# Preparing sequences two ahead, scaling the sent rows on ScalarE, and putting the experts behind the fourth sequence in a fused two-layer kernel

## Chip, cores and metric

One core of one Trainium2 chip. The metric is the device time of one execution in microseconds, lower is better. The engines are TensorE (PE, with its weight loads as PEld), VectorE (DVE), ScalarE (ACT), GpSimd (POOL) and SyncE (SP), which issues most of the DMAs. Each works through its own list of instructions in order and waits on semaphores.

## The reference

Eight sequences of 256 tokens, width 256, pass two layers. Cut to what matters:

```
xn = layernorm(x)
x  = x + linear_attention(xn) * silu(int8_ffn(xn))        # layer zero, 32 heads
xn = layernorm(x)
s  = causal_softmax_attention(xn)                         # layer one, 16 heads of 16
e  = sigmoid(xn @ gate_w.T); two experts of eight per token
m  = shared_expert(xn) + sum over the two chosen of expert(xn * e)
out = x + s * silu(m)
```

Layer zero's attention output is divided by its root mean square over all 2048 columns before it is multiplied with the gate branch, so the last step of layer zero has to be complete before layer one can begin with its sequences (the first one is prepared earlier).

## The kernel before

Float32 products are made as three products of a high and a low part each. Layer zero (`linear_attention`) is 64 steps (`STEPS`), two of whose outputs per step are projected back by `back(t, s, pair, u)` into PSUM bank 5 and added to `acc` by DVE's `accumulate`. `sum_squares` then adds up the squares over the columns, one matmul a tile.

Layer one (`layer_one`) writes every engine's order out by hand. Its attention has 64 steps (`STEPS1`), eight (`TWOS`) for each sequence `b`; step `g` handles two heads. A step goes round the engines: PE makes the scores (`scores(g)`, L2036 and L2038), DVE takes their maxima (`maxima(g)`, L1592 and L1593), ACT the exponentials (`exps(g)`, L1867 and L1869), PE turns them (`turns(g)`, L2047), DVE copies them to SBUF (`copy_turns(g)`, L1600) and PE multiplies them with the values every second step (`product`, L2064). `ahead(g)` says which scores follow `turns(g)` on PE: the next step's during sequence 0, the step after next later on.

During sequence 0, at step `m`, the later sequence `p = m + 1` is prepared: DVE makes layer zero's branch (`layer0_branch`, into the single buffer `oS`), POOL adds it to `x` (`add_branch`, L1395), DVE takes mean and variance (`moments`), POOL the root (`power`, L1399) and the centred rows (`centre`, L1406, into the single buffer `xn`), PE turns them (`turn_x`, L1980), ACT and DVE split them (`high_x`, `low_x`), PE projects the values. In the same loop POOL splits one of five staged pieces of expert weights behind each sequence (`split_staged`, L1384), whose high part ACT has made (`high_staged`).

The router's choice is made on DVE in sequence 1. Then POOL scales 32 tiles of rows and sends each by an indirect DMA (`send_rows`, L1443 and L1446) to DRAM, sorted by expert, and between them spreads reciprocal sums and values (`spread_sums`, L1431, and `spread_values`). PE waits for the sums of a sequence in `turn_sums(b)` (L2155), in step 1 of the next one. Behind sequence `CUT - 1` stand the experts: 28 pairs of tiles (`experts()`). After them the remaining sequences' attention runs, and in it, at the steps `SUMMED[q]`, the expert outputs of sequence `q` are fetched back (`fetch_parts`, POOL's indirect DMAs, L1455), paired (L1462), summed by DVE, gated by ACT and DVE and added by POOL into the output.

Of the kernel before, what the change touches and what calls it, by code (L numbers as in the profile page):

```python
# [26 lines left out]
P = 128  # L27
# [36 lines left out]
def slopes():  # L64
    base = 1.0 / 2.0 ** (8.0 / HEADS0)
    factor = 1.0 - 0 / (32 - 1 + 1e-05) + 1e-05
    return [base ** (h + 1.0) * factor for h in range(HEADS0)]

# [238 lines left out]
def linear_attention(nc, bank, ident, identb, ones, xn1, xn_hi, xn_lo, decay, acc, ssq, x, g16, mv, rstd,  # L307
# [9 lines left out]
    with ExitStack() as ctx:  # L317
# [94 lines left out]

        def rows(h):

            return slice(h * D0, (h + 1) * D0)
# [200 lines left out]
        def _(dve):  # L616
# [34 lines left out]
            def accumulate(t, s, u):  # L651
                dve.wait_ge(out_done, 2 * t + u + 1)

                wait(dve, acc_done, 2 * t + u - 1)
                m = GT * (s // 2) + 2 * u
                part = acc[:, m:m + 2, :].rearrange("p t n -> p (t n)")
                dve.tensor_tensor(part, bank[5][:], part, ALU.add).then_inc(acc_done, 1)  # L657
# [83 lines left out]
            def first_squares():  # L741

                dve.wait_ge(squares_summed, BT)
                dve.tensor_scalar(ms_first[:], bank[1][:, 0:BT], 1.0 / (HEADS0 * D0), 1e-5, ALU.mult, ALU.add)\
                    .then_inc(ms_first_done, 1)
# [87 lines left out]
        def _(pe):  # L833
# [100 lines left out]
            def sum_squares(m0, m1):  # L934

                pe.wait_ge(ssq_added, STEPS - BODY + 2 * ((m1 + GT - 1) // GT))
                for m in range(m0, m1):
                    pe.matmul(bank[1][:, m:m + 1], ssq[:, m * P:(m + 1) * P], ones[:], start=True, stop=True)\
# [19 lines left out]

            def back(t, s, pair, u):
# [3 lines left out]
                wait(pe, acc_done, 2 * t + u)  # L963
                for m in range(2):
                    toks = slice((2 * u + m) * P, (2 * u + m + 1) * P)
                    for a, b in ((gated_hi, wo_hi), (gated_hi, wo_lo), (gated_lo, wo_hi)):
                        last = pe.matmul(bank[5][:, m * HID:(m + 1) * HID], a[:, s % 2, toks], b[i][:],  # L967
# [58 lines left out]
ORDER = [8 * k + i for k in range(HEADS1 // 8) for i in (0, 2, 4, 6, 1, 3, 5, 7)]  # L1026

# [12 lines left out]
CUT = 5  # L1040
AT = TWOS * CUT
SUMMED = [AT + 3 + 5 * q // 2 for q in range(BATCHES)]


def ahead(g):
# [7 lines left out]
    return [g + 2]  # L1053

# [11 lines left out]
def layer_one(nc, bank, two, x, xn, acc, g16, mv, rstd, ident, identb, ones, wqkv, wqkv_in, cleared, rows_d, parts_d,  # L1066
# [105 lines left out]
    scale = sb("scale", [P, 2, TILES], F32)  # L1172
    owner = sb("owner", [P, ROUTED], F32)
# [48 lines left out]
    rows_out = [sem(f"rows_out{i}") for i in range(4)]  # L1222
# [65 lines left out]
    def _(sp):  # L1288
# [17 lines left out]
        def load_rows(j):  # L1306
            if j == 0:
                sp.wait_ge(wv_split, 1)
                sp.wait_ge(wqkv_split, 1)
                for r in range(4):  # L1310
                    sp.wait_ge(rows_out[r], 16 * (2 * TILES // 4))
# [38 lines left out]
    def _(pool):  # L1350
# [83 lines left out]
        def send_rows(u):  # L1434


            c, t, r = u % 2, u // 2, u % 4
            if u == 0:
                pool.wait_ge(route, LINKS)
                pool.wait_ge(raw_split, len(STAGED))  # L1440
# [5 lines left out]
            pool.indirect_dma_start(rows_d, bass.IndirectOffsetOnAxis(ap=at_i[:, c, t:t + 1], axis=0),  # L1446
                                    xs[:, r], None).then_inc(rows_out[r], 16)
# [29 lines left out]
        split_values()  # L1477
        tables()
# [11 lines left out]
        sent = 0  # L1490
        for b in range(1, CUT):
            spread_sums(b - 1, 1)
            spread_values(b + 1)
            if b > 1:
                for u in range(5):
                    send_rows(sent)
                    sent += 1
            spread_sums(b, 0)
            for u in range(5 if b > 1 else 2):
                send_rows(sent)  # L1500
                sent += 1
# [4 lines left out]
        for q in range(BATCHES):  # L1506
            pair_parts(q)
            if q:
                add(q - 1)
                if q + 1 < BATCHES:  # L1510
                    fetch_parts(q + 1)
            for b, f, after in ((CUT, 0, 0), (CUT, 1, 2), (CUT + 1, 0, 3), (CUT + 1, 1, 5), (CUT + 2, 0, 6)):
                if q == after:
                    spread_sums(b, f)
# [771 lines left out]
```

## Time and profile before

| what | value |
|---|---|
| median of 3 runs | 1166.56 us (1165.53 to 1168.57) |
| the profiled execution's own time | 1167.72 us |
| its span, first to last instruction | 1165.7 us |
| PE, DVE, ACT, POOL busy | 88%, 59%, 47%, 39% of the span |
| mean granted TensorE clock | 0.918 of full speed |

The busy share is an average over very different stages: layer zero ends near 695 us, sequence 0 of layer one near 834 us, the sequences 1 to 4 near 956 us, the experts near 1055 us, and the sequences 5 to 7 fill the rest. The granted clock is in parts of full speed (2.4 GHz); 0.5 is the lower of the two levels (1.2 GHz), and a mean between is a stretch that has both.

### The profile page before, as it was taken

How to read it: one execution, taken by the hardware profiler on the slowest of the kernel's cores; microseconds unless marked ns; L12 is line 12 of the kernel's file. 1: busy time of each engine (PE TensorE's matmuls, PEld its weight loads, DVE VectorE, ACT ScalarE, POOL GpSimd, SP SyncE). 2: the span in 40 equal slices, each digit the busy share in tenths (PEclk: the TensorE clock that was granted, in tenths of full speed). 3: DMA queues.
4: the chain of work that ended last, by engine and by line, in shares of the span. 5: the costliest groups of instructions: out<-in, count | busy, mean ns of one | idle time of the engine just before them, and what ended most of it. 6: DMA issues, size and time to landing. Idle time of an engine off the chain costs nothing. (4 is left out here: it accounts for less than half of the span.)

```text
span 1165.7 us, 22948 instructions
## 1 busy us (share of the span) xinstructions
PE 1021.9 (88%) x7985; PEld 851.3 (73%) x7985; DVE 685.3 (59%) x1595; ACT 542.1 (47%) x1284; POOL 454.0 (39%) x452
## 2 busy tenths in 40 slices
PE   5999999999999999999999975434688978998874
PEld 4888888888888888888888865323566658886652
DVE  7857656566566666666576553223576644556764
ACT  7545545455555455455554421212345433555452
POOL 7324323233342243243243244454128781004671
PEclk9999999999999999999999965656799888999878
DMA  6301001001001001010000001010001113543330
GB/s 231 151 1 46 2 1 46 0 0 45 0 0 45 0 0 45 0 45 0 0 1 1 1 12 62 28 40 1 1 10 46 42 42 110 163 138 107 101 100 19
DMA packets 29019, 49.05 MB, mean 42 GB/s; under 512 B 3277, under 2 KB 23757, under 8 KB 28877
## 3 DMA queue, kind: packets, MB, share of 16 engines
q1 hardware_dynamic: 25883, 39.81, 10.2%
q0 software_dynamic: 3072, 8.39, 2.2%
q8 instruction: 39, 0.64, 0.2%
q14 instruction: 25, 0.20, 0.1%
HBM read 34.43 MB, written 18.87 MB: 46 GB/s over the span
## 5 line engine op out<-in xcount | busy, mean ns | idle before, releaser
L462 POOL TENSOR_TENSOR gated_lo<-gated,gated_hi 128x512 fp32r<-128x512 f32 x64 | 82.9, 1295 | 359.5 <-ACT gated_hi L567 359.5
L648 DVE SCALAR_TENSOR_TENSOR gated<-th,two 128x512 f32<-128x512 f32 x64 | 44.0, 687 | 129.7 <-ACT sq L572 125.3
L657 DVE TENSOR_TENSOR acc<-bank,acc 128x512 f32<-128x512 f32 x128 | 88.3, 690 | 47.2 <-PE bank L967 47.1
L841 PE MATMUL bank<-xn_hi,w_hi 128*128 128x512 f32 x254 | 106.7, 420 | 0.9 <-ACT q L522 0.9
L628 DVE TENSOR_TENSOR aw<-two,decay 128x256 f32<-128x256 f32 x256 | 106.4, 416 | 0.0
L841 PE MATMUL bank<-xn_lo,w_hi 128*128 128x512 f32 x254 | 100.1, 394 | 0.0
L841 PE MATMUL bank<-xn_hi,w_lo 128*128 128x512 f32 x254 | 99.4, 391 | 0.0
L930 PE MATMUL two<-aw,v 128*64 128x256 f32 (+1 forms) x1024 | 98.6, 335 | 0.0
L1867 ACT ACTIVATE prob<-two,nmax 128x256 f32<-128x256 f32 x128 | 60.8, 475 | 78.4 <-DVE nmax L1593 78.2
L635 DVE TENSOR_TENSOR q_lo<-q,q_hi 128x512 fp32r<-128x512 f32 x64 | 52.2, 816 | 64.9 <-ACT q_hi L526 64.7
L2047 PE MATMUL two<-ident,prob 128*128 128x128 f32 x384 | 61.5, 302 | 30.7 <-ACT prob L1869 23.2
L1600 DVE COPY probT<-two 128x768 f32<-128x768 f32 x64 | 60.4, 944 | 41.3 <-PE two L2047 41.1
L930 PEld LDWEIGHTS two<-aw,v 128*64 128x64 f32 x1024 | 64.1, 138 | 27.4 <-issue 0.9
L470 POOL TENSOR_TENSOR ssq<-ssq,sq 128x512 f32<-128x512 f32 x64 | 83.4, 1303 | 0.0
L967 PE MATMUL bank<-wo_hi,gated_hi 128*128 128x256 f32 x256 | 74.4, 291 | 5.0 <-DVE acc L657 4.7
L2047 PEld LDWEIGHTS two<-ident,prob 128*128 128x128 f32 x384 | 48.1, 155 | 41.6 <-ACT prob L1869 31.0
L911 PE MATMUL two<-q_hi,k_hi 64*128 64x256 f32 (+1 forms) x512 | 74.6, 287 | 0.0
L967 PE MATMUL bank<-wo_hi,gated_lo 128*128 128x256 f32 x256 | 72.8, 284 | 0.0
L967 PE MATMUL bank<-wo_lo,gated_hi 128*128 128x256 f32 x256 | 72.7, 284 | 0.0
L629 DVE TENSOR_TENSOR aw<-two,decay 128x128 f32<-128x128 f32 x256 | 72.0, 281 | 0.0
L911 PE MATMUL two<-q_hi,k_lo 64*128 64x256 f32 (+1 forms) x512 | 71.5, 274 | 0.0
L911 PE MATMUL two<-q_lo,k_hi 64*128 64x256 f32 (+1 forms) x512 | 71.4, 274 | 0.0
(271 smaller groups left out, 2975.0 us busy)
## 6 DMA issues: line engine op xcount, KB each, us to landing
w_stage<-in_w SPq DMA_DIRECT2D x16, 640.5 KB, 4.9
parts<-ys SPq DMA_DIRECT2D x28, 256.0 KB, 2.1
wqkv<-rows SPq DMA_DIRECT2D x20, 256.0 KB, 2.9
raw<-in_w SPq DMA_DIRECT2D x4, 768.0 KB, 4.5
x<-in_x SPq DMA_DIRECT2D x4, 512.0 KB, 6.0
yg<-parts SPq DMA_DIRECT2D x8, 256.0 KB, 2.7
out<-xo SPq DMA_DIRECT2D x8, 256.0 KB, 2.2
wqkv<-in_wqkv SPq DMA_DIRECT2D x1, 776.0 KB, 9.6
```

Source lines behind the costliest of these rows:

```text
L462: pool.tensor_tensor(gated_lo[:, s % 2, :], gated[:], gated_hi[:, s % 2, :].bitcast(F32), ALU.subtract).then_inc(gated_split, 1)
L470: pool.tensor_tensor(ssq[:, g * GROUP:(g + 1) * GROUP], ssq[:, g * GROUP:(g + 1) * GROUP], sq[:], ALU.add).then_inc(ssq_added, 1)
L628: dve.tensor_tensor(aw[:, j, 0:2 * P], bank[SCORE[j]][:, 0:2 * P], decay[:, head, :], ALU.mult)
L629: dve.tensor_tensor(aw[:, j, 2 * P:3 * P], bank[SCORE[j]][:, 2 * P:3 * P], decay[:, head, 0:P], ALU.mult).then_inc(decayed, 1)
L657: dve.tensor_tensor(part, bank[5][:], part, ALU.add).then_inc(acc_done, 1)
L841: last = pe.matmul(out, a[:, i, c, cols], b[:, c, toks], start=(c == 0 and a is w_hi and b is xn_hi), stop=(c == CH - 1 and a is w_lo))
L911: part = pe.matmul(bank[SCORE[2 * b + h]][:, o:o + n], a[rows(h), keys:keys + P], m[rows(h), queries], start=(a is k_hi and m is q_hi), st ...
L930: last = pe.matmul(out, v[:, s // 2 % 2, 2 * b + tile, s % 2, r], cols, start=(tile == 0), stop=(tile == 1))
L967: last = pe.matmul(bank[5][:, m * HID:(m + 1) * HID], a[:, s % 2, toks], b[i][:], start=(a is gated_hi and b is wo_hi), stop=(a is gated_lo))
L1600: dve.tensor_copy(probT[:, r:r + 2, :], turn_banks()[:, :, 0:3 * P]).then_inc(turn_copied, 1)
L1867: act.activation(prob[:, r, 0:2 * P], s[:, i, 0:2 * P], ACT.Exp, bias=nmax[:, n, 1:2], accum_out=sums[:, 1, h:h + 1])
L2047: last = pe.transpose(bank[6 + i][:, to * P:(to + 1) * P], prob[:, 2 * (g % 2) + i, block * P:(block + 1) * P], ident[:])
```

## The change

Line numbers in the text are those of the kernel before.

- Layer one's sequences are prepared two ahead: at step `m` of sequence 0 DVE makes the branch and moments of sequence `m + 3`, and POOL adds sequence `b + 1`'s branch and takes its root behind the centring of sequence `b`. Branch and moments of sequence 2 stand ahead of the first maxima.
- The five staged pieces are split elsewhere (`STAGED_AT`): two in the steps 3 and 5 of sequence 0, three in sequence 1; on POOL they stand behind the whole preparation.
- ACT scales the rows that are sent (`scale_rows`, two in each step of sequences 2 and 3, a new operand `shift` from DVE), POOL only issues the DMAs. `xs` has eight slots instead of four, and shares its memory with `ys` and `th`, so the first `tanh` waits until all rows have landed.
- `CUT` is 4 instead of 5, with new `SUMMED` steps, a new POOL order, and `turn_sums` and `project_out` one expert pair later.
- DVE's queries and ACT's keys of the next sequence stand one step behind PE's projection of them.
- At the end of layer zero the outputs go to two PSUM banks in turn, ten matmuls without use (`fill`) stand between the last two steps' outputs and seven behind the first `turn_x`, and each sum of squares has 32 columns instead of one.

```diff
@@ layer zero
+        def at_end(t):
+            return isinstance(t, int) and t >= STEPS - 3
+        def out_bank(t, u):
+            return bank[0 if u and at_end(t) else 5]
...
-                wait(pe, acc_done, 2 * t + u)
+                wait(pe, acc_done, 2 * t + u - (at_end(t) and 2 * t + u > 2 * STEPS - 6))
...
+            fill(10)
             for u in range(2):
                 back(STEPS - 1, BODY - 1, PAIRS - 1, u)
@@ layer one
+STAGED_AT = [(0, 3), (0, 5), (1, 2), (1, 4), (1, 6)]
-CUT = 5
+CUT = 4
-SUMMED = [AT + 3 + 5 * q // 2 for q in range(BATCHES)]
+SUMMED = [AT + after for after in (4, 8, 11, 15, 18, 22, 27, 30)]
+def later(b):
+    return (6, 7) if b == 0 else (4, 6) if b == 1 else (3, 5)
...
-    xs = sb("xs", [P, 4, HID], F32)
-    ys = sb("ys", [P, 3, BT, HID], F32)
-    th = sb("th1", [P, 2, BT, P], F32)
+    xs = sb("xs", [P, 12, HID], F32)
+    ys = xs[:, 0:6].rearrange("p (r t) n -> p r t n", t=BT)
+    th = xs[:, 8:10].rearrange("p r (t n) -> p r t n", t=BT)
@@ POOL, send_rows and the order
-            wait(pool, rows_out[r], 16 * (u // 4))
-            pool.tensor_scalar(xs[:, r], x[:, t], mv[:, t, 0:1], scale[:, c, t:t + 1], ALU.subtract, ALU.mult)\
-                .then_inc(scaled, 1)
             pool.wait_ge(scaled, u + 1)
...
         for b in range(2, BATCHES):
-            add_branch(b)
-            power(b)
             centre(b)
+            if b + 1 < BATCHES:
+                add_branch(b + 1)
+                power(b + 1)
             if b == 3:
                 spread_values(1)
-            if b - 2 < len(STAGED):
-                split_staged(b - 2)
         spread_sums(0, 0)
+        split_staged(0)
+        split_staged(1)
+        spread_sums(0, 1)
+        spread_values(2)
+        split_staged(2)
+        spread_sums(1, 0)
+        split_staged(3)
+        split_staged(4)
+        for b in range(2, CUT):
             spread_sums(b - 1, 1)
             spread_values(b + 1)
+            for u in range(8):
+                send_rows(16 * (b - 2) + u)
             spread_sums(b, 0)
+            for u in range(8, 16):
+                send_rows(16 * (b - 2) + u)
@@ DVE
+        layer0_branch(2)
         values(0)
+        moments(2)
         maxima(0)
...
                 if b == 0 and p < BATCHES:
+                    if p + 2 < BATCHES:
+                        layer0_branch(p + 2)
                     low_x(p)
-                    if p + 1 < BATCHES:
-                        layer0_branch(p + 1)
...
-                    if p + 1 < BATCHES:
-                        moments(p + 1)
+                    if p + 2 < BATCHES:
+                        moments(p + 2)
@@ ACT
+        def scale_rows(u):
+            c, t, r = u % 2, u // 2, u % 8
+            if u == 0:
+                act.wait_ge(route, LINKS + 2)
+                act.wait_ge(raw_split, len(STAGED))
+            wait(act, rows_out[r], 16 * (u // 8))
+            act.activation(xs[:, u % 8], x[:, t], ACT.Identity, bias=shift[:, c, t:t + 1], scale=scale[:, c, t:t + 1])\
+                .then_inc(scaled, 1)
...
+            if i == 0:
+                for r in range(8):
+                    act.wait_ge(rows_out[r], 16 * (2 * TILES // 8))
@@ the end, POOL (extract)
+        add(5)
+        fetch_parts(7)
+        spread_sums(6, 1)
+        pair_parts(6)
```

DVE in sequence 0 of layer one, before: behind the copy of step 0's turned tiles come the low part of the next sequence, the branch of the one after it (`oS`), the maxima, a value copy and the moments (`stats`, `mv`, `var`).

```order
L1600 COPY probT<-two 128x768
L1571 TENSOR_TENSOR xl<-bank,xh 128x2x256
L1554 SCALAR_TENSOR_TENSOR oS<-acc,rms,g 128x256 x2
L1592 TENSOR_REDUCE nmax<-two 128x2
L1593 TENSOR_REDUCE nmax<-two 128x2
L1586 COPY acc<-two 128x256
L1561 BN_STATS stats<-x 128x6 x2
L1564 BN_AGGR mv<-stats 128x2 x2
L1566 TENSOR_SCALAR var<-mv 128x2
```

The same place now:

```order
L1653 COPY probT<-two2 128x768
L1607 SCALAR_TENSOR_TENSOR oS<-acc,rms,g16 128x256 x2
L1624 TENSOR_TENSOR xl<-bank0,xh 128x2x256
L1645 TENSOR_REDUCE nmax<-two0 128x2
L1646 TENSOR_REDUCE nmax<-two0 128x2
L1639 COPY acc<-two1 128x256
L1614 BN_STATS stats1<-x 128x6 x2
L1617 BN_AGGR mv1<-stats1 128x2 x2
L1619 TENSOR_SCALAR var1<-mv1 128x2
```

The branch has moved ahead of the low part and belongs to a sequence one further on.

POOL in sequence 0, before, where one sequence follows another (add, root, centre, and then a staged piece):

```order
L1395 TENSOR_TENSOR x<-x,oS 128x512
L1399 TENSOR_TENSOR rstd<-var,half 128x2
L1406 TENSOR_SCALAR xn<-x,mv,rstd 128x256 x2
L1384 TENSOR_TENSOR w_lo<-raw,w_hi 128x512 x3
L1395 TENSOR_TENSOR x<-x,oS 128x512
```

Now:

```order
L1439 TENSOR_SCALAR xn1<-x,mv1,rstd1 128x256 x2
L1428 TENSOR_TENSOR x<-x,oS 128x512
L1432 TENSOR_TENSOR rstd1<-var1,half1 128x2
L1439 TENSOR_SCALAR xn1<-x,mv1,rstd1 128x256 x2
L1428 TENSOR_TENSOR x<-x,oS 128x512
```

The staged piece is gone from between the sequences, and the centring of a sequence stands ahead of the adding and the root of the next one.

POOL in sequence 2, before: reciprocal sums, the values of sequence 3, and the rows that are scaled and sent one after the other.

```order
L1431 TENSOR_TENSOR rsum<-rinv,one 128x128 x2
L1417 TENSOR_TENSOR vm<-acc,bv 128x8x16 x4
L1443 TENSOR_SCALAR xs<-x,mv,scale 128x256
L1446 DMA rows<-xs,at_i 5120x256
L1443 TENSOR_SCALAR xs<-x,mv,scale 128x256
L1446 DMA rows<-xs,at_i 5120x256
```

POOL at the same place now:

```order
L1464 TENSOR_TENSOR rsum<-rinv,one 128x128 x2
L1450 TENSOR_TENSOR vm<-acc,bv 128x8x16 x4
L1475 DMA rows<-xs,at_i 5120x256 x8
L1464 TENSOR_TENSOR rsum<-rinv,one 128x128 x2
L1475 DMA rows<-xs,at_i 5120x256 x8
```

The scaling has left POOL; eight sends stand in each half of a sequence instead of five. ACT has it now, behind each step's four exponentials:

```order
L1945 ACTIVATE xs<-x,shift,scale 128x256 x2
L1927 ACTIVATE prob,sums<-two,nmax 128x256
L1929 ACTIVATE prob,sums<-two,nmax 128x128
L1927 ACTIVATE prob,sums<-two,nmax 128x256
L1929 ACTIVATE prob,sums<-two,nmax 128x128
L1945 ACTIVATE xs<-x,shift,scale 128x256 x2
```

## Rows read from the trace of the kernel before

**Rows 1.** The page's 40 slices of the span, TensorE busy and granted clock

```profile
PE   5999999999999999999999975434688978998874
...
PEclk9999999999999999999999965656799888999878
```

**Rows 2.** Windows: us, busy PE, PEld, DVE, ACT, POOL (counts), clock, DMA share, GB/s

```profile
718.96:827.85 108.89, 54.66 (x284) 42.76 (x285) 32.86 (x78) 25.64 (x89) 45.97 (x48) 0.60 0.06 19
...
833.83:870.02 36.19, 28.42 (x245) 20.56 (x246) 28.34 (x106) 15.19 (x68) 8.07 (x12) 0.91 0.02 8
870.02:894.87 24.85, 24.20 (x230) 18.09 (x229) 18.40 (x32) 14.88 (x67) 20.26 (x23) 1.00 0.11 38
894.87:927.08 32.21, 28.94 (x230) 20.94 (x229) 18.67 (x32) 14.87 (x67) 26.16 (x29) 0.84 0.12 42
927.08:955.63 28.55, 24.42 (x204) 17.59 (x203) 16.66 (x29) 13.26 (x59) 24.26 (x27) 0.88 0.12 43
955.63:1055.36 99.73, 89.57 (x695) 83.10 (x695) 48.48 (x110) 49.16 (x113) 9.82 (x13) 0.97 0.42 130
...
1055.36:1150.80 95.44, 76.34 (x608) 54.75 (x607) 68.51 (x109) 46.22 (x199) 56.09 (x61) 0.82 0.29 89
```

**Rows 3.** Timeline of one step of sequence 0: start, us, what

```profile
756.49 4.13 POOL L1384 TENSOR_TENSOR w_lo<-raw,w_hi 128x256 fp32r<-128x256 f32 x6 [8.00 <-ACT w_hi L1824]
760.57 1.26 POOL L1395 TENSOR_TENSOR x<-x,oS 128x512 f32<-128x512 f32 x1
...
764.08 2.43 POOL L1406 TENSOR_SCALAR xn<-x,mv,rstd 128x256 f32<-128x256 f32 x2 [0.18 <-POOL rstd L1399]
...
766.57 1.12 PE L1980 MATMUL bank<-ident,xn 128*128 128x128 f32 x4 [11.06 <-POOL xn L1406]
...
767.61 1.65 PE L2036 MATMUL two<-kT,qm 32*128 32x256 f32 x8
...
768.35 0.69 DVE L1571 TENSOR_TENSOR xl<-bank,xh 128x512 fp32r<-128x512 f32 x1 [4.38 <-ACT xh L1828]
768.96 0.87 DVE L1554 SCALAR_TENSOR_TENSOR oS<-acc,rms,g 128x256 f32<-128x256 f32 x2
...
769.84 0.69 DVE L1592 TENSOR_REDUCE nmax<-two 128x2 f32<-128x512 f32 x1
...
770.89 0.47 ACT L1867 ACTIVATE prob<-two,nmax 128x256 f32<-128x256 f32 x1 [2.58 <-DVE nmax L1593]
...
772.67 0.88 PE L2047 MATMUL two<-ident,prob 128*128 128x128 f32 x6 [0.29 <-ACT prob L1869]
```

**Rows 4.** Timelines of DVE and of POOL near 1093 us

```profile
1092.98 2.07 DVE L1734 SCALAR_TENSOR_TENSOR gy<-thy,yg 128x512 f32<-128x512 f32 x1
...
1093.24 1.25 POOL L1462 TENSOR_TENSOR yg<-yg 128x512 f32<-128x512 f32 x1
```

**Rows 5.** The page's group of DVE's copies of the turned tiles

```profile
L1600 DVE COPY probT<-two 128x768 f32<-128x768 f32 x64 | 60.4, 944 | 41.3 <-PE two L2047 41.1
```

**Rows 6.** Timeline of POOL's sends and fetches, and of a wait of PE

```profile
874.74 1.22 POOL L1443 TENSOR_SCALAR xs<-x,mv,scale 128x256 f32<-128x256 f32 x1
876.24 1.08 POOL L1446 DMA_INDIRECT rows<-xs,at_i  x1 [0.28 <-POOL xs L1443]
...
901.62 0.76 POOL L1431 TENSOR_TENSOR rsum<-rinv,one 128x128 f32<-128x128 f32 x2
902.34 1.69 POOL L1417 TENSOR_TENSOR vm<-acc,bv 128x128 f32<-128x128 f32 x4
...
1059.25 0.95 POOL L1455 DMA_INDIRECT yg<-parts,at_i  x1 [0.30 <-issue]
...
964.90 1.11 PE L2155 MATMUL bank<-ident,rsum 128*128 128x128 f32 x4 [4.93 <-POOL rsum L1431]
```

**Rows 7.** Who PE waited for from 1055 to 1159 us: total, times, longest

```profile
PE two L2047 <- ACT prob L1869: 15.1, 6, 5.1
```

**Rows 8.** Timeline of PE's last outputs of layer zero

```profile
686.88 0.55 PE L967 MATMUL bank<-wo_hi,gated_hi 128*128 128x256 f32 x1 [0.88 <-DVE acc L657]
```

More of the change, by code:

```diff
@@ L957, in linear, with fill @@
                 last.then_inc(linear_done, 1)
+            def fill(n):
+                for _ in range(n):
+                    pe.matmul(bank[2][:], identb[:], wb[:].rearrange("p c n -> p (c n)"), start=True, stop=True)
             def back(t, s, pair, u):
@@ L1221, in layer_one @@
     scaled = sem("scaled")
-    rows_out = [sem(f"rows_out{i}") for i in range(4)]
+    rows_out = [sem(f"rows_out{i}") for i in range(8)]
     gx_in = [sem(f"gx_in{i}") for i in range(3)]
@@ L1505, in _ @@
         fetch_parts(1)
[L1506 to L1514, printed above, removed]
-                    if f and b + 2 < BATCHES:
-                        spread_values(b + 2)
-        spread_sums(BATCHES - 1, 1)
-        add(BATCHES - 1)
+        pair_parts(0)
+        spread_sums(4, 0)
+        add(0)
+        fetch_parts(2)
+        pair_parts(1)
+        spread_sums(4, 1)
+        spread_values(6)
+        add(1)
+        fetch_parts(3)
+        pair_parts(2)
+        add(2)
+        fetch_parts(4)
+        spread_sums(5, 0)
+        pair_parts(3)
+        spread_sums(5, 1)
+        spread_values(7)
+        add(3)
+        fetch_parts(5)
+        pair_parts(4)
+        add(4)
+        fetch_parts(6)
+        spread_sums(6, 0)
+        pair_parts(5)
+        add(5)
+        fetch_parts(7)
+        spread_sums(6, 1)
+        pair_parts(6)
+        add(6)
+        spread_sums(7, 0)
+        pair_parts(7)
+        spread_sums(7, 1)
+        add(7)
     @block.vector
@@ L1723, in router_tiles @@
             dve.tensor_scalar(owner_i[:], owner[:], float(EXPERTS - 1), None, ALU.min).then_inc(route, 1)
+            for c in range(2):
+                last = dve.scalar_tensor_tensor(shift[:, c], mv[:, :, 0], -1.0, scale[:, c], ALU.mult, ALU.mult)
+            last.then_inc(route, 1)
         def sum_parts(q):
@@ L1886, in tanh @@
         def tanh(i):
+            if i == 0:
+                for r in range(8):
+                    act.wait_ge(rows_out[r], 16 * (2 * TILES // 8))
             act.wait_ge(up_done, i + 1)
@@ L1954, in _ @@
                 if b + 1 < BATCHES:
-                    if m == (6 if b == 0 else 4):
+                    if b and m == later(b)[0] + 1:
                         keys(b + 1, 0)
-                    if m == (7 if b == 0 else 5):
+                    if m == later(b)[1] + 1:
                         keys(b + 1, 1)
+                if b and m == 0 and later(b - 1)[1] == TWOS - 1:
+                    keys(b, 1)
+                if (b, m) in STAGED_AT:
+                    high_staged(STAGED_AT.index((b, m)))
+                if 2 <= b < CUT:
+                    for u in range(2):
+                        scale_rows(16 * (b - 2) + 2 * m + u)
                 for q in range(BATCHES):
@@ L1969, in three, with fill @@
             return pe.matmul(out, a_lo, b_hi, start=False, stop=last)
+        def fill(n):
+            for _ in range(n):
+                pe.matmul(bank[5][:].rearrange("p (i n) -> p i n", i=4), identb[:],
+                          identb[:].rearrange("p (o n) -> p o n", o=1).to_broadcast([P, 4, P]), start=True, stop=True)
         def turn_x(b):
@@ L2189, in _ @@
         turn_x(0)
+        fill(7)
         pe.wait_ge(ms_done, 1)
```

68 lines of the change are left out of this document (32 added, 36 removed).

## The prediction

> **What bounds the kernel now.** I read the 40 slices first, then stage by stage. In the slices [rows 1] TensorE is at nine tenths up to slice 24 (layer zero), drops to 3 to 6 tenths for the five slices in which sequence 0 of layer one runs, at granted clocks of five to seven tenths, and comes back later with dips. Layer zero is bound by PE and the change hardly touches it. So I cut layer one at the starts of the turns of step 0, 7, 8, 16, 24, 32, 39, 40 and 63 [rows 2]. Seven steps of sequence 0 take 108.89 us, 15.6 each, of which PE is busy for 7.8 and DVE and ACT for less, POOL for 6.6: nobody is full, so it is a chain. Sequence 2 takes 24.85 us with PE busy for 24.20 at the full clock: that is what PE alone needs, 3.11 a step. Sequence 3 does the same work in 32.21 and seven steps of sequence 4 in 28.55 (4.08 a step), with POOL busy for 26.16 and 24.26. The last 23 steps take 95.44, 4.15 each, clock 0.82.
>
> The timeline of one step of sequence 0 [rows 3] shows the chain. POOL splits a piece (756.49, 4.13 us), only then adds the branch (760.57), DVE's moments follow, POOL's root and centring (764.08 to 766.51), PE's turning, the low part on DVE (768.35), the maxima (769.84), the exponentials (770.89) and the turns at 772.67; behind those ACT makes the next piece's high part, for which POOL waited 8.00 us. One link after the other, though only the part from the turning on concerns this step's attention.
>
> **Sequence 0.** Three things leave the chain: the piece on POOL, its high part on ACT, and add, moments, root and centring, which are done a step earlier. Two loops stay. POOL's own: adding starts at 760.57 and centring ends at 766.51 [rows 3], 5.94 us. The attention's, counted from the start of a step's turns: at the full clock turns 0.9 [rows 3], `turn_x` half of the 1.12 at the low clock, scores about half of 1.65 plus the masks, so scores end near 2.8. DVE copies (0.94 [rows 5]) to 1.8, makes the branch (0.87) to 2.7, the low part (0.69) to 3.4, the maxima (from 769.84 to 770.89, 1.05) to 4.5, and exponentials take 1.78 until the turns (770.89 to 772.67): 6.2 us a step. At the low clock PE alone needs the 7.8 above, and with the product's step, which alternates, the chain waits for it: about 8.3.
>
> One thing speaks against 6.2 even at the full clock. POOL centres the next sequence from the end of `turn_x`, at 1.5 to 3.95, and DVE's branch, with two inputs in SBUF, wants to run from 1.8. A DVE operation with two SBUF inputs next to a POOL operation took 2.07 us and ended 0.56 after POOL's at 1094.49 ended [rows 4]: it stood still until POOL was through. Then the branch ends near 4.85, the low part at 5.5, the maxima at 6.6 and the step at 8.3. I take 8.2 for either clock: 7 x 8.2 = 57.4 instead of 108.9, **-51.5**. Bounds: 6.2 (43.4, 14 us less) and 9.2 (64.4, 7 us more).
>
> The Trainium skill (SBUF — State Buffer, section "SBUF: two separate sides") says that VectorE with two SBUF inputs and GpSimd take a shared port pair as an exclusive lock, and that the loser blocks fully. That is a rule against this change, since it overlaps exactly such operations that the chain kept apart before; the two rows above agree with it. By the lock the step is 8.3, without it 6.2, a difference of 14 us in the sum.
>
> In front of step 0 the branch of sequence 2 (0.87), its addition on POOL (1.26) and its moments (estimated at 1.3 of the 2.25 us that moments and root take between 761.83 and 764.08) now stand ahead of the first maxima, less what overlaps the value copy: **+3.2**. At the end of layer zero PE waits 0.88 us for DVE's addition before a group of outputs [rows 8], and before each of the last three; the two banks remove 2.6. The ten `fill` matmuls have no row of their kind; they cost between nothing (they stand where PE may wait for POOL's low part anyway) and 5.5, ten times the 0.55 of the first output matmul [rows 8]. They lie nearer to the first, so I take 1.6: **-1.0**. The seven others stand under POOL's root of the sums and the wider sums of squares under their weight loads; both I cost at 0, and at 1 us together if that cover is gone.
>
> **Sequence 1** keeps its 36.19: DVE's router sets it [rows 2]. It gains three high parts on ACT (15.19 of 36.19 busy) and 10 us of splitting on POOL (8.07 busy), so both have room. The queries no longer make DVE wait for PE. I put 0, with -4 and +4 as bounds.
>
> **Sequences 2 and 3.** Before, a row costs POOL 1.22 for scaling, a gap of 0.28 and 1.08 for the send, 2.6 us in all [rows 6]. Without the scaling a send is 1.08 plus the gap of 0.30 that the fetches show [rows 6] at most, so 1.25 to 1.38, and 16 of them with the sums (0.76 twice) and the values (1.69) [rows 6] are 23 to 25 us per sequence. That is just under PE's 24.85. The last pair of sends ends, by this count, just before `turn_sums` wants the sums; waits like that at 964.90 [rows 6], and the low clock behind them (0.84 and 0.88 in sequences 3 and 4 [rows 2]), should be gone. ACT gets two operations a step, at 0.47 each [rows 3] 0.94; with 14.88 busy over eight steps it comes to 2.8 of 3.11. What is queued behind `scale_rows` on ACT are the exponentials of the next step, which run a step ahead of PE, so a short wait for a slot is covered. I take 25.5 for sequence 2 (+0.65) and 22.5 for seven steps of sequence 3. The latter replace 32.21 + 28.55 = 60.76, since one sequence less stands ahead of the experts: **-38.3**. Bounds -2 and +6.
>
> **Experts.** From the last turns before to the first behind them 99.73 us [rows 2], in it PE's wait of 4.93 for POOL's sums at 964.90 [rows 6]. POOL is no longer late and `turn_sums` stands one pair later: **-4.9**. New is the first `tanh`'s wait for all rows; the last sends end while PE does the first two pairs, so I put 0, and 5 if not.
>
> **The last part** has 31 steps instead of 23. PE alone would need 31 x 3.11 = 96.4; the pace of before would give 31 x 4.15 = 128.7. Before, PE waited six times for exponentials, 15.1 us [rows 7], because DVE stood behind POOL's pairing with 8 outputs in 24 steps; now they have 32 steps, about 13 us for each, against POOL's 7.7 (four fetches at 1.25 [rows 6], one pairing of 1.25 [rows 4], an addition of 1.26 [rows 3]). But fetch 7 stands ahead of the sums of sequence 6 that PE wants in step 25, and the output 4 at step 18 is close. I allow three stalls of 2.5 us, each with 1.5 lost to a lower clock behind it, as in sequence 3: 96.4 + 12 = 108.5. **+13.1**; bounds -12 and +20. The end behind step 63 is unchanged.
>
> **Sum.** 3.2 - 1.0 - 51.5 + 0.65 - 38.3 - 4.9 + 13.1 = -78.75. The profiled execution took 1167.72, which gives 1089.0; it was 1.16 above the median of the runs, so 1087.8, rounded to **1088**.
>
> **Rivals.**
> 1. *The lock does not bite in sequence 0* (DVE gets in ahead of the centring, or PE stays so close behind that they never meet). Then 6.2 a step: 1088 - 14 = 1074. For it: at the low clock the branch starts before the centring. Against it: rows 4. Chance 0.13.
> 2. *The last part keeps its pace.* DVE, busy for 68.5 of 95.4 us there, still stands behind POOL, the clock falls each time, and 31 steps take 128.7: 1088 + 20 = 1108. For it: the pairings are still ordered ahead of sums on POOL. Against it: less work per step on both. Chance 0.13.
> 3. *Preparing ahead does not unhook the chain*: `oS` and `xn` are single buffers, so the centring waits for the turning and the adding for the centring. If the 5.94 of POOL's loop comes in series with the turning, the low part and the rest (6.2) again, a step is 12.2 and the time 1088 + 28 = 1116. Against it: the loop waits only for `turn_x`, which comes early in a step. Chance 0.07.
> 4. *The other side: slower than before.* ACT works in order, and each `scale_rows` may wait for a slot that POOL has yet to send and the DMA to empty. If that wait shows at each of 32 rows, the exponentials and so PE stop with it. To bring back the 79 us it would take 2.5 us a row, about what a row cost POOL before; it begins where a send needs over 1.55 us (half a step), against 1.25 to 1.38. Chance 0.02.
> 5. *Nothing that can be told from no change*: gains of sequence 0 given back whole. 0.01.
>
> **How the numbers follow.** The forecast (each stage near its value) has 0.64. Its own terms' bounds, not all on one side at once, make 1074 to 1104. The range of 1070 to 1110 takes in rivals 1 and 2 and leaves out 3 to 5 and the outer ends, under 2 in 10. A measurement of this kernel tells about 0.3% (3.5 us) from no change. Slower is rival 4 and a part of the unknown, 0.03; same 0.01; faster 0.96.
>
> **What would show it.** Seven steps of sequence 0 in 50 to 62 us, with the branch on DVE at up to 3 us when POOL centres beside it; 0.87 throughout would be rival 1. Sequence 2 and 3 near 25 us with PE at nine tenths and no wait for the sums over 1 us. Turns to turns across the experts near 95. The last 31 steps at 3.5 us, with a wait of PE for the sums of sequence 6. The prediction is wrong if sequence 0's steps take over 9.5 us, if ACT waits for slots, or if the last part stays above 4 us a step.

## The result, and the profile after

The changed kernel takes 1081.48 us (median of 4 runs, 1079.77 to 1082.77) against 1166.05 us for the kernel before beside it: a ratio of 0.927, with a 95% interval of 0.925 to 0.930. Forecast was 1088, in a range of 1070 to 1110. The profiled execution took 1081.98 us, with a span of 1080.2.

From here on line numbers are those of the kernel shown. The page of the kernel after, its slices:

```profile
PE   4999999999999999999999999568688989998885
...
PEclk9999999999999999999999999878899999999987
```

Against [rows 1] the hole behind layer zero is two slices long, with a third at six tenths near step 7, instead of five, and its clock is at seven to eight tenths instead of five to seven. The windows by stage, cut at DVE's copies of the turned tiles of steps 0, 7, 8, 16, 24, 31, 32 and 63 (us, busy PE, PEld, DVE, ACT, POOL, clock, DMA share, GB/s):

```profile
716.29:762.93 46.64, 39.86 (x284) 31.71 (x282) 31.24 (x71) 21.89 (x86) 35.93 (x37) 0.82 0.06 18
762.93:771.55 8.62, 6.09 (x40) 5.44 (x40) 4.06 (x8) 3.81 (x17) 0.77 (x3) 0.80 0.30 94
771.55:809.00 37.45, 29.05 (x255) 21.20 (x255) 29.58 (x110) 17.25 (x64) 11.98 (x15) 0.86 0.04 12
809.00:835.25 26.25, 23.34 (x222) 17.36 (x220) 18.55 (x33) 22.28 (x84) 17.20 (x23) 1.00 0.19 67
835.25:859.39 24.14, 22.51 (x202) 16.45 (x202) 15.61 (x26) 18.89 (x73) 16.37 (x22) 0.93 0.22 77
859.39:955.00 95.61, 87.87 (x698) 81.48 (x700) 49.21 (x112) 51.19 (x117) 6.43 (x11) 1.00 0.44 138
955.00:1063.94 108.94, 93.64 (x834) 68.39 (x830) 82.31 (x140) 61.39 (x265) 59.74 (x69) 0.94 0.26 78
```

The first line answers to the first of [rows 2]: the same 284 matmuls, 39.86 us busy at a clock of 0.82 instead of 54.66 at 0.60, in 46.64 us instead of 108.89. PE is now busy for 85% of that stretch. What it waited for there before is gone: from the copy of step 0 to that of step 7 it waited six times for the rows that POOL centres, 52.9 us in all (total, times, longest):

```profile
PE bank L1980 <- POOL xn L1406: 52.9, 6, 11.1
```

In the kernel after its longest waits there are 3.5 us in four for exponentials and 3.1 in four for the low part of x. The fourth and fifth answer to sequences 2 and 3: POOL's 26.16 of 32.21 us in sequence 3 has become 16.37 of 24.14 in seven of its steps. The last has 31 steps, those of before 23.

Layer zero's end was forecast at almost nothing and shortened by 6.8 us. Three windows from the same point of both kernels, first before, then after:

```profile
672.12:678.66 6.54, 4.74 (x54) 4.03 (x54) 4.60 (x14) 1.75 (x3) 2.91 (x3) 1.00 0.00 0
678.66:684.35 5.69, 5.69 (x39) 4.58 (x37) 3.41 (x10) 0.00 (x0) 2.35 (x3) 0.62 0.00 0
684.35:695.27 10.92, 8.00 (x34) 7.12 (x32) 4.10 (x7) 1.23 (x2) 2.50 (x3) 0.50 0.01 2
```

```profile
671.69:676.21 4.52, 4.52 (x54) 3.99 (x54) 3.49 (x12) 1.75 (x3) 0.89 (x1) 1.00 0.00 0
676.21:679.90 3.69, 3.69 (x39) 3.19 (x37) 2.37 (x6) 0.00 (x0) 2.62 (x4) 1.00 0.00 0
679.90:688.49 8.59, 6.30 (x43) 4.81 (x43) 7.36 (x15) 1.25 (x3) 4.37 (x5) 1.00 0.01 2
```

In the first line before, PE is idle for 1.80 of 6.54 us. It is one wait, which I had not listed, and the clock stands at 0.62 and 0.50 behind it; after, there is no wait there and the clock stays full. PE before, then PE after:

```profile
677.87 0.35 PE L967 MATMUL bank<-wo_hi,gated_hi 128*128 128x256 f32 x1 [1.80 <-DVE acc L657]
```

```profile
681.66 2.11 PE L977 MATMUL two<-wb,identb 128*128 128x512 bf16 x9
...
685.58 0.39 PE L990 MATMUL bank<-wo_hi,gated_hi 128*128 128x256 f32 x1 [1.81 <-POOL gated_lo L474]
```

The filling matmuls take 2.11 us and end before POOL's low part is there, so they cost nothing.

One step of sequence 0 in the kernel after, without PE's projections (start, us, what):

```profile
741.78 1.54 PE L2129 MATMUL two<-ident,prob 128*128 128x128 f32 x6 [0.66 <-ACT prob L1929]
...
743.36 0.96 DVE L1653 COPY probT<-two 128x768 f32<-128x768 f32 x1 [0.19 <-PE two L2129]
...
744.24 1.11 DVE L1607 SCALAR_TENSOR_TENSOR oS<-acc,rms,g 128x256 f32<-128x256 f32 x2
744.28 2.67 POOL L1439 TENSOR_SCALAR xn<-x,mv,rstd 128x256 f32<-128x256 f32 x2 [0.31 <-PE bank L2062]
...
745.27 0.68 DVE L1624 TENSOR_TENSOR xl<-bank,xh 128x512 fp32r<-128x512 f32 x1
...
746.92 1.27 POOL L1428 TENSOR_TENSOR x<-x,oS 128x512 f32<-128x512 f32 x1
```

The branch starts 0.04 us ahead of the centring and runs beside it. By the argument from [rows 4] its second half might have stood still until 746.95; it is done at 745.35, 0.24 us over its undisturbed 0.87. Elsewhere in the stage it starts 0.37 us behind the centring (724.44 against 724.07) and still takes 0.87. This is one profile: six kernels with the same code from step 0 to 7, this one among them, took 44.0 to 47.1 us there, the fastest at a clock of 0.95 and this one at 0.82.

### The profile page after: what moved, and what is told of

Same layout as the page of the kernel before. It is cut to its first block and busy times, and to the rows that moved or that the text cites. A ratio compares the mean times of both kernels' runs of the same rounds, so it can differ in the third digit from the quotient of the medians.

```text
span 1080.2 us, 22988 instructions
## 1 busy us (share of the span) xinstructions
PE 991.1 (92%) x8001; PEld 828.8 (77%) x8002; DVE 683.4 (63%) x1597; ACT 557.4 (52%) x1316; POOL 414.1 (38%) x420
## 5 line engine op out<-in xcount | busy, mean ns | idle before, releaser
L534 ACT ACTIVATE q<-bank 128x512 f32<-128x512 f32 x64 | 38.4, 600 | 65.8 <-PE bank L854 64.4
```

## The experiments

All but the last are the kernel after with one or two edits. Times are medians, with the ratio to the kernel before beside it and its 95% interval; that kernel's median was 1166.8 in two of the comparisons and 1167.5 in the first. The table gives stages of each profiled execution, in us: when DVE starts layer one's first operation, the mean squares of layer zero's output (`ms`; the expectations call this point the first moments), from there to the copy of step 0, then from copy to copy of the steps named. "24 to E" ends where the turns stand ahead of the experts (31 after, 39 before), "E" is the step across them, "to 63" the rest, "end" what follows copy 63.

| kernel | `ms` | to 0 | 0-7 | 7-8 | 8-16 | 16-24 | 24 to E | E | to 63 | end |
|---|---|---|---|---|---|---|---|---|---|---|
| before | 695.31 | 25.23 | 108.42 | 5.78 | 36.45 | 24.84 | 60.51 | 99.96 | 95.32 | 13.88 |
| after | 688.50 | 27.79 | 46.64 | 8.62 | 37.45 | 26.25 | 24.14 | 95.61 | 108.94 | 16.26 |
| one ahead | 689.60 | 25.45 | 68.50 | 8.62 | 37.04 | 26.26 | 24.51 | 95.08 | 108.90 | 15.84 |
| staged in 0 | 690.37 | 28.74 | 90.32 | 8.62 | 37.04 | 26.29 | 28.38 | 97.32 | 104.63 | 14.19 |
| both | 688.70 | 24.05 | 108.21 | 8.64 | 37.54 | 26.25 | 24.11 | 98.28 | 105.57 | 16.45 |
| POOL scales | 690.13 | 27.80 | 46.65 | 8.62 | 37.45 | 25.01 | 42.93 | 115.10 | 104.52 | 14.19 |
| cut at 5 | 689.44 | 28.66 | 44.01 | 8.64 | 37.58 | 26.23 | 50.59 | 92.46 | 96.74 | 15.55 |
| no fill | 690.25 | 28.74 | 44.03 | 7.56 | 38.18 | 26.23 | 23.23 | 97.22 | 104.18 | 14.18 |
| one bank | 693.34 | 28.20 | 44.85 | 9.77 | 37.99 | 26.23 | 23.22 | 97.16 | 104.14 | 14.20 |
| tail as before | 694.31 | 28.29 | 47.10 | 8.63 | 37.52 | 26.23 | 24.09 | 98.28 | 105.60 | 16.45 |
| same step | 688.38 | 27.81 | 46.92 | 5.77 | 36.66 | 26.22 | 24.10 | 98.31 | 105.51 | 16.42 |
| branch late | 690.33 | 27.64 | 44.69 | 10.15 | 37.56 | 26.24 | 24.08 | 98.41 | 105.54 | 16.46 |
| same step, late | 689.42 | 28.52 | 45.42 | 5.78 | 41.81 | 26.24 | 23.21 | 97.00 | 104.19 | 14.21 |

Kernels whose code in a stage is the same scatter there: 44.0 to 47.1 in "0-7", 7.6 to 10.2 in "7-8", 36.7 to 38.2 (and 41.8 once) in "8-16", and up to 5 in the last three columns. A single profile settles no difference smaller than that. The profiled execution without the fill took 1075.54 us, 7 under its kernel's median.

**The preparation one ahead again.** In sequence 0 DVE's branch and moments and POOL's addition and root serve the next sequence again, and the branch stands behind the low part, as before. POOL's order, then DVE's branch (the moments move likewise):

```diff
+            add_branch(b)
+            power(b)
             centre(b)
-            if b + 1 < BATCHES:
-                add_branch(b + 1)
-                power(b + 1)
...
-                    if p + 2 < BATCHES:
-                        layer0_branch(p + 2)
                     low_x(p)
+                    if p + 1 < BATCHES:
+                        layer0_branch(p + 1)
```

> The changed kernel with the preparation of a sequence one step ahead again (order of branch, moments, add, root and centring as before), everything else as changed. Theory A: the two-ahead order is what took the chain apart. Then add, moments, root, centring, turning, split, maxima, exponentials stand in one chain again, without the staged piece: about 12 us a step for steps 1 to 6 against 6.7, less the 2.5 us in front of step 0: 1081 + 30 = about 1111 us. Rival: the staged pieces were the larger part of the chain and one ahead is enough: under 1090 us.

Measured: 1101.94 us, 0.943 (0.940 to 0.946), between the two and nearer to the first. The seven steps take 68.5 us, 9.8 each, 22 us more than after. A step of it:

```profile
747.04 0.87 DVE L1604 SCALAR_TENSOR_TENSOR oS<-acc,rms,g 128x256 f32<-128x256 f32 x2
...
748.00 1.27 POOL L1428 TENSOR_TENSOR x<-x,oS 128x512 f32<-128x512 f32 x1 [3.40 <-DVE oS L1604]
...
750.89 0.72 POOL L1432 TENSOR_TENSOR rstd<-var,half 128x2 f32<-128x2 f32 x1 [1.62 <-DVE var L1616]
...
751.79 2.42 POOL L1439 TENSOR_SCALAR xn<-x,mv,rstd 128x256 f32<-128x256 f32 x2 [0.18 <-POOL rstd L1432]
...
756.66 0.87 DVE L1604 SCALAR_TENSOR_TENSOR oS<-acc,rms,g 128x256 f32<-128x256 f32 x2
```

Branch, addition, moments, root, centring, turning, high and low part stand one behind the other, and the next branch comes at 756.66, 9.6 us on.

**The staged pieces in sequence 0 again.** POOL splits each behind a centring:

```diff
-STAGED_AT = [(0, 3), (0, 5), (1, 2), (1, 4), (1, 6)]
+STAGED_AT = [(0, 1), (0, 2), (0, 3), (0, 4), (0, 5)]
...
+            if b - 2 < len(STAGED):
+                split_staged(b - 2)
```

> The changed kernel with all five staged pieces split inside sequence 0 again, one behind each sequence on POOL and in steps 1 to 5 on ACT; preparation stays two ahead. Theory A: POOL's loop becomes add, moments, root, centring and piece, 5.9 + 3.7 = 9.6 us, and binds five steps at about 10 instead of 6.7: +13 to +17 us, less up to 3 us in sequence 1: about 1095 us. Rival: a piece fits where POOL waits, since the loop has one sequence of slack: under 1086 us.

Measured: 1126.98 us, 0.965 (0.962 to 0.967). Both totals expected were far too low: the seven steps alone take 44 us more, not 13 to 17. Its timeline:

```profile
763.59 1.50 ACT L1881 ACTIVATE w_hi<-raw 128x1536 fp32r<-128x1536 f32 x1
765.17 3.70 POOL L1417 TENSOR_TENSOR w_lo<-raw,w_hi 128x512 fp32r<-128x512 f32 x3 [6.52 <-ACT w_hi L1881]
768.85 2.43 POOL L1439 TENSOR_SCALAR xn<-x,mv,rstd 128x256 f32<-128x256 f32 x2
...
771.34 1.11 PE L2059 MATMUL bank<-ident,xn 128*128 128x128 f32 x4 [6.90 <-POOL xn L1439]
...
772.49 0.60 ACT L1885 ACTIVATE xh<-bank 128x512 fp32r<-128x512 f32 x1 [7.40 <-PE bank L2059]
...
775.35 0.68 DVE L1621 TENSOR_TENSOR xl<-bank,xh 128x512 fp32r<-128x512 f32 x1
...
777.00 0.47 ACT L1924 ACTIVATE prob<-two,nmax 128x256 f32<-128x256 f32 x1 [3.91 <-DVE nmax L1643]
```

I had added the piece's time on POOL. But its high part is queued on ACT behind the step's exponentials; those wait for the maxima, those stand behind the low part, and that waits for the turning of what POOL centres only behind the previous piece. With the piece the whole step is one ring again, nearly 16 us (the high part of x at 756.55 and again at 772.49), although the branch is still made two ahead.

**Both.** The two edits together:

> After with both parts of sequence 0 undone: the branch, addition, moments and root one ahead, and the staged pieces split in sequence 0's steps, as before. Seven steps took 46.64 us with both parts, 68.50 with only the first undone (+21.9) and 90.32 with only the second undone (+43.7). Theory A (both lie on the same ring of engines, in series): the costs add up, 46.6 + 21.9 + 43.7 = 112 us, near the 108.42 of the kernel before, and the total is about 1082 + 62 = 1144 us. Rival (two rings of their own, of which the longer sets the pace): the seven steps stay near 90 to 95 us and the total near 1130.

Measured: 1139.56 us, 0.977 (0.974 to 0.980). The seven steps take 108.21 us, those of the kernel before 108.42. So these two parts are the whole gain of sequence 0, 22 and 44 us taken alone and 61.6 together, near their sum: one ring, not two of their own.

**POOL scales the sent rows again.**

```diff
+            pool.tensor_scalar(xs[:, r], x[:, t], mv[:, t, 0:1], scale[:, c, t:t + 1], ALU.subtract, ALU.mult)
...
             pool.indirect_dma_start(rows_d, ...)
...
-                    for u in range(2):
-                        scale_rows(16 * (b - 2) + 2 * m + u)
```

> The changed kernel with the rows scaled on POOL again (eight slots kept). Theory A: 16 rows at 2.6 us and 3.2 us of sums and values make 45 us per sequence on POOL against 26 now, and the sums come late: +30 to +38 us, about 1115 us. Rival: PE waits for POOL only at the sums, so that only the excess over the slack shows, and the first tanh's wait takes the rest: about 1095 us.

Measured: 1114.34 us, 0.955 (0.952 to 0.958), as expected. Sequence 2 is even shorter by it (25.01 us, where every kernel with the scaling on ACT took 26.2 to 26.3, so the scaling costs some 1.2 us there): the debt falls due in sequence 3 and across the experts. The longest of PE's waits, and the windows of the stages "24 to E" and "E":

```profile
PE bank L2239 <- POOL rsum L1464: 36.0, 2, 18.5
```

```profile
835.66:878.59 42.93, 24.53 (x202) 17.99 (x202) 15.77 (x27) 12.51 (x58) 37.65 (x38) 0.72 0.13 46
878.59:993.69 115.10, 90.75 (x698) 83.89 (x700) 49.22 (x112) 49.73 (x114) 22.27 (x25) 0.91 0.38 119
```

Two waits of 18 us for sums that stand behind the sends on POOL, which is busy for 37.65 of 42.93 us.

**The experts behind the fifth sequence again.** `CUT = 5`, with `SUMMED` and POOL's order of before for the last part (not shown); the rows are still sent in sequences 2 and 3.

```diff
-CUT = 4
+CUT = 5
-SUMMED = [AT + after for after in (4, 8, 11, 15, 18, 22, 27, 30)]
+SUMMED = [AT + 3 + 5 * q // 2 for q in range(BATCHES)]
```

> The changed kernel with the experts behind the fifth sequence again, with the order of the outputs on POOL as before; rows are sent in sequences 2 and 3 only. Theory A: in the last part PE waits for DVE and DVE for POOL's pairing, so 23 steps take about 95 us as before, and sequence 4, now without sends, 25: 120 against 109, so about 1092 us. Rival: the place of the experts does not matter and the last part runs at 3.5 us a step either way: 1079 to 1084 us.

Measured: 1091.51 us, 0.935 (0.932 to 0.938), as expected. The 23 steps behind the experts take 96.74 us, 4.2 each, where 31 take 108.94, 3.5 each. PE's waits for exponentials behind the experts, here and in the kernel after:

```profile
PE two L2112 <- ACT prob L1912: 14.5, 5, 5.1
```

```profile
PE two L2129 <- ACT prob L1929: 10.9, 10, 1.8
```

The long waits of [rows 7] are back with the cut at five; with 31 steps there are ten short ones. The edit takes the place of the experts and the order behind them together, so it doesn't say how much is due to either.

**Layer zero's tail: no filling matmuls, one bank, and both.** The first leaves the fills out, the second has one bank, the third leaves out `fill(10)` and has one bank:

```diff
-            fill(10)
...
-        fill(7)
```

```diff
-            return isinstance(t, int) and t >= STEPS - 3
+            return False
```

> The changed kernel without the ten and the seven matmuls without use; two banks stay. The end of layer zero came 6.8 us earlier than before where I had 1.0. Theory A: the two banks did it, by taking away a wait of 1.8 us behind which the granted clock fell to half; without the fill PE idles 4 us for POOL's low part and the clock may fall there for the last outputs only: 0 to +2 us, 1081 to 1084 us. Rival: the fill keeps the clock up and is most of the 6.8: +3 to +5 us, 1085 to 1087 us.

> The changed kernel with all of layer zero's outputs in one bank again; the fill stays. Theory A: the wait of 1.8 us and the falling clock come back: +4 to +6 us, about 1086 us. Rival: the fill is what holds the clock, one bank costs only the three waits of 0.9 us: +1 to +2.6 us, about 1083 us.

> After without the ten filling matmuls at the end of layer zero and with one bank again for its last outputs. Alone, either edit left the total within 1.5 us of after, though layer one's first moments came 1.75 and 4.8 us later. Theory A (both are worth what the start of the moments shows, and something later gives a part back by chance of clock): the moments start at about 695 instead of 688.5, as in the kernel before, and the total is 1085 to 1089. Rival (the layer-zero tail is worth nothing in the total): 1080 to 1083, and the later stages get shorter by as much as the moments start later.

Measured: 1082.91 (0.929, 0.927 to 0.931), 1080.87 (0.928, 0.925 to 0.930) and 1087.68 us (0.932, 0.929 to 0.934). `ms` starts 1.8, 4.8 and 5.8 us later than after. The first and the third came out as theory A had it. The second has theory A's start and neither's total. Of the 4.8 its total shows nothing: from step 31 to the end it reads 215.5 us against 220.8 in the kernel after, in code that the edit does not touch, and I can't say by which mechanism. Both together cost 5 us by the ratios, each of which has a margin of nearly 3, and the intervals touch. So the tail's worth in the total is likelier near 5 than near 0, and is not settled.

**Queries and keys of sequence 1 in the step of their projection.** In the kernel after they stand a step later, and PE waited at step 7:

```profile
763.80 0.98 DVE L1631 TENSOR_SCALAR qm<-bank,par,bqm 128x256 f32<-128x256 f32 x2
...
765.46 0.92 PE L2118 MATMUL two<-kT,qm 32*128 32x256 f32 x8 [2.56 <-DVE qm L1631]
```

```diff
-                if b + 1 < BATCHES:
+                if b and b + 1 < BATCHES:
                     if m == later(b)[0] + 1:
                         queries(b + 1, 0)
...
+                if b == 0 and m >= 6:
+                    queries(1, m - 6)
...
+                if b == 0 and m >= 6:
+                    keys(1, m - 6)
```

> The changed kernel with the queries and keys of sequence 1 made in the step of their projection, as before; later sequences keep the new order. PE waited 2.56 us for them before the scores of step 8. Theory A: that wait goes and 2 to 3 us of the 2.8 that step 7 has become longer: about 1079 us. Rival: DVE then waits for PE's projection instead and the maxima come later: 1081 to 1083 us.

Measured: 1078.00 us, 0.923 (0.921 to 0.926), the fastest of all. Step 7 takes 5.77 us instead of 8.62, as expected; the interval just reaches that of the kernel after.

**The branch behind the maxima**, alone and with the edit above:

```diff
-                        layer0_branch(p + 2)
                     low_x(p)
...
                     maxima(k)
+                if b == 0 and p + 2 < BATCHES:
+                    layer0_branch(p + 2)
```

> The changed kernel with the branch of the sequence two ahead made behind the maxima on DVE instead of ahead of the low part. It leaves the path of the step (0.87 us, five times) and meets POOL at another time. Theory A: 3 to 4 us less, about 1078 us. Rival: POOL's adding then waits for the branch, and moments, root and centring bind the step: 1081 to 1086 us.

> The queries and keys of sequence 1 in the step of their projection (which alone gave 1078.0), and the branch of layer zero behind the maxima of each step instead of ahead of them (which alone shortened steps 0 to 7 from 46.6 to 44.7 us but lengthened step 7 from 8.6 to 10.2). Theory A (the late branch only lost because the step 7 to 8 waited for the queries): 0 to 7 near 44.8, 7 to 8 near 5.8, total about 1076. Rival (a step is a ring, and what is put later in it comes back): 0 to 7 near 46.6 and the total 1078 to 1080.

Measured: 1082.81 (0.928, 0.926 to 0.930) and 1078.24 us (0.926, 0.923 to 0.928). Alone it reads 44.69 us in the steps instead of 46.64 and 10.15 in step 7 instead of 8.62; both lie within the scatter of kernels with the same code there. Its total is the rival's, and as the rival had it the centring now mostly waits for POOL's own root and not for PE (6.03 us from one centring to the next); but that this costs anything is not shown. With the queries in place step 7 takes 5.78 us, as with the queries alone (5.77), and the total is no better than theirs. Its profile shows how little one profile says here: the stretch from step 8 to 16, whose code is the same in both, with the same 255 matmuls, first in the combined kernel and then in the one with the queries alone:

```profile
769.14:811.00 41.86, 34.84 (x255) 25.07 (x255) 28.74 (x110) 19.01 (x72) 12.84 (x17) 0.76 0.04 10
```

```profile
768.88:805.54 36.66, 29.09 (x255) 21.21 (x255) 28.59 (x110) 18.86 (x72) 12.85 (x17) 0.91 0.04 12
```

Both have a wait of 4.7 us for DVE in it, where the router's operations stand, and one of 1.66 us further on. Behind the first both clocks fall to 0.50. Behind the second only that of the combined kernel does. From there to the end of the stretch, the same 92 matmuls:

```profile
796.35:811.00 14.65, 14.65 (x92) 10.73 (x92) 8.57 (x18) 6.92 (x28) 6.53 (x8) 0.65 0.01 1
```

```profile
794.91:805.54 10.63, 10.06 (x92) 7.66 (x92) 8.43 (x18) 6.77 (x28) 6.54 (x8) 1.00 0.01 2
```

That is 4.0 of the 5.2 us between them.

**The port by itself.** A kernel of its own, executed once, whose output is only a copy of its input. DVE makes 8 operations with two SBUF inputs (the branch's form, 128x256), alone, beside POOL's `tensor_scalar` (the centring's form, 128x256) and beside POOL's `tensor_tensor` (the addition's and pairing's form, 128x512), then 8 with one input in PSUM beside each.

> No part of the layers, the output is the input: a measurement of what VectorE and GpSimd cost each other. Eight DVE operations of the branch's form (two SBUF inputs, 128x256) alone, eight POOL operations of the centring's form and four of the adding's form (128x512) alone, then DVE's beside each, then DVE's with one PSUM input beside each. Theory A (the term in the prediction: DVE stands still until POOL is through, for a centring): DVE's operations beside the centring's form take over 1.2 us each or POOL's grow by as much. Theory B, from the changed kernel's trace (branch 0.87 to 1.12, centring 2.43 to 2.89): beside the centring's form both grow by less than a third, and only beside the adding's form, which has two SBUF inputs, do they exclude each other. With a PSUM input nothing grows in either.

DVE's timeline, then POOL's (start, us; x8 or x4 operations in the sum):

```profile
8.91 3.25 DVE L47 SCALAR_TENSOR_TENSOR vout<-a,mv,g 128x256 f32<-128x256 f32 x8 [3.18 <-DMA x<-in_x]
26.93 4.15 DVE L47 SCALAR_TENSOR_TENSOR vout<-a,mv,g 128x256 f32<-128x256 f32 x8 [14.77 <-POOL pout L86]
37.12 7.90 DVE L47 SCALAR_TENSOR_TENSOR vout<-a,mv,g 128x256 f32<-128x256 f32 x8 [6.04 <-POOL pout L81]
44.95 2.73 DVE L52 TENSOR_TENSOR vout<-bank,a 128x256 f32<-128x256 f32 x8
```

```profile
12.38 9.63 POOL L81 TENSOR_SCALAR pout<-x,mv 128x256 f32<-128x256 f32 x8 [11.94 <-DVE vout L47]
21.98 4.92 POOL L86 TENSOR_TENSOR pout<-x,a 128x512 f32<-128x512 f32 x4
26.88 10.20 POOL L81 TENSOR_SCALAR pout<-x,mv 128x256 f32<-128x256 f32 x8
37.06 4.91 POOL L86 TENSOR_TENSOR pout<-x,a 128x512 f32<-128x512 f32 x4
```

Beside `tensor_tensor` DVE takes 7.90 us, nearly its own 3.25 and POOL's 4.91 one after the other. Nearly all of it is in the first operation, which starts 0.06 us behind POOL's first and ends only behind POOL's fourth (at 41.97):

```profile
37.12 5.13 DVE L47 SCALAR_TENSOR_TENSOR vout<-a,mv,g 128x256 f32<-128x256 f32 x1 [6.04 <-POOL pout L81]
```

So DVE is not let in between POOL's operations either. Beside `tensor_scalar` it takes 4.15, and POOL loses 0.57. The standstill that [rows 4] showed is real, but it comes with the one form of POOL and not with the other. The two differ in width (512 and 256 columns) as well as in their inputs (two tensors, or one with two values per partition); which of these decides is not shown. The form with a PSUM input takes 2.73 us beside the one and 2.74 beside the other, with POOL at the times it has alone; DVE's time alone was not taken for it.

## Why the prediction was right, and where it was not

The spans differ by 85.5 us where the sum said 78.75. The total came this near partly by luck: two terms were too small by 16 us together, and the others gave 9 of them back. By its terms:

- **In front of step 0**: +2.6, forecast +3.2. Undoing it (one ahead, and both) gives back 2.3 and 3.7.
- **End of layer zero**: -6.8, forecast -1.0. The step that failed is the count of waits: I took the four of 0.88 us from [rows 8] and overlooked the one of 1.80 ahead of them, and with it that a second bank removes not only the idle time but the slower clock that stood behind it (0.62 and 0.50 against 1.00). The tail experiment brings back 5.8 us at that point and some 5, not settled, in the total.
- **Seven steps of sequence 0**: -61.8, forecast -51.5. The mechanism, loops unhooked by both moves, was right: undone together they bring back 108.2. What failed is "it stood still until POOL was through", carried from a `tensor_tensor` of POOL [rows 4] to a `tensor_scalar`. The rival without the lock (6.2 a step) was nearer: 6.7 a step, with the branch at 0.87 to 1.12 us. The port kernel shows why. By the Trainium skill (SBUF — State Buffer, section "SBUF: two separate sides") the lock holds against any GpSimd operation that reads SBUF, and the centring reads SBUF; here 8 operations beside such a one took 4.15 us instead of 3.25, and only beside POOL's `tensor_tensor` did they queue (7.90). The measurement decides. The forecast also held that at the low clock a step would take about 8.3 in any case; the clock was 0.82, not 0.60, and PE was busy for 5.7 us a step, not 7.8. What clock was missing is most of the rest: at 0.95 the same stage took 44.0 (cut at 5), and the sum had 43.4 for the full clock.
- **How the 61.8 divides** I had not worked out, and in the experiments I got it wrong: the place of the pieces is the larger part (44 us alone, against 22 for the preparation), since the piece's high part on ACT closes the ring.
- **Sequence 1**: +3.8 with step 7, forecast 0. "The queries no longer make DVE wait" was true, but they now came a step late for PE (2.56 us). Moving them took 2.9 us from that step. The remaining 1.0 is within the scatter there (36.7 to 38.2 and more).
- **Sequence 2**: +1.4, forecast +0.65, with a send every 1.27 us on POOL, inside the forecast's 1.25 to 1.38. The scaling on ACT is about 1.2 of it: with POOL scaling the sequence took 25.01.
- **Sequences 3 and 4**: -36.4, forecast -38.3; sequence 3 took 24.1 instead of 22.5, with the clock at 0.93 for a part of it. Across the experts -4.4, forecast -4.9; PE still waits 1.35 us for the sums there, over the 1 that the forecast allowed, and the first `tanh` stood still for 4.5 us until the rows had landed, and behind it PE waits 1.56 us.
- **The last part**: +13.6, forecast +13.1, 3.5 us a step. The size fits in this profile and by some luck: the other kernels with the same code there took 104.1 to 105.6 us (108.9 in one), which would be +9 to +10. The make-up differs too: instead of three stalls of 2.5 us there are ten short waits for exponentials, 10.9 us in all. (The forecast's 7.7 us of POOL's work for an output is 7.5 by its own rows; nothing hangs on it.) The one that was named, fetch 7 ahead of the sums of sequence 6, is there:

```profile
1041.87 0.94 POOL L1484 DMA_INDIRECT yg<-parts,at_i  x1 [0.30 <-issue]
1042.83 0.76 POOL L1464 TENSOR_TENSOR rsum<-rinv,one 128x128 f32<-128x128 f32 x2
```

```profile
1043.65 0.71 PE L2237 MATMUL bank<-ident,rsum 128*128 128x128 f32 x4 [1.62 <-POOL rsum L1464]
```

- **The end**: +2.4, forecast 0. Not explained by the change: kernels with the same code there have 14.2 or 16.4 us.

Slots for the sent rows never stopped ACT, so the rival on the other side did not begin. Open stays where one bank's 4.8 us went.

Taken alone from the kernel after, the parts are worth 58 us (preparation and pieces), 33 (scaling on ACT) and 10 (the cut). That is more than the 85 measured, so what a part is worth depends on the others. A likely reason, which no run tests, is that scaling on POOL costs more with the earlier cut, which leaves it less time ahead of the experts.

## What to carry to other kernels

Where nobody is busy for more than half of a stretch, look for the ring and for every queue that closes it; a piece of work that merely waits its turn on an in-order engine (here a copy on ScalarE behind the exponentials) can tie a whole step together, and costs then more than its own duration (8.7 us for each of the five pieces, whose work is 1.5 on ScalarE and 3.7 on GpSimd). When a work item leaves a chain, ask of each consumer whether it now comes a step late. A wait of a microsecond or two on TensorE can cost the slower clock behind it as well (4.0 us behind one of 1.66 in one kernel, nothing in another), so list all of them, not only the ones beside the edit.

## What the runs showed of the hardware

- VectorE with two SBUF inputs waits out a GpSimd `tensor_tensor` of 128x512 (7.90 us for 8 operations that take 3.25 alone), and hardly a GpSimd `tensor_scalar` of 128x256 (4.15). With one of its inputs in PSUM it took 2.73 and 2.74 us beside them.
- It waits out not one GpSimd `tensor_tensor` but all that follow without a gap: one operation, started 0.06 us behind the first of four, took 5.13 us and ended behind the last (one execution).
- The same wait of 1.66 us was followed by a granted clock of 0.65 in one kernel and 1.00 in another over the same 92 matmuls, 14.65 against 10.63 us. Stages with such waits need medians of several runs.
